# A four-layer image kernel with a selective scan: another split of the scan's units over the engines, wide side steps, a new order

## The diff under test

- `KINDS` is another list: per image 55 units of kind D, 44 P and 29 Z, where there were 58, 48 and 22.
- The passes are taken in another order (direction 0: half 0, 1; direction 1: half 1, 0; and so on), so that two passes that end in the same half follow one another and go on adding in `y_acc`; the copies of `y_acc` for passes 1 and 5 and two of the four identity adds go.
- Silu, softplus, the copy of dt and `dt * u` work on both banks of `work` in one 1024-wide instruction.
- The first moment of the norms 1 to 3 comes from accumulators of the instructions that write the data.
- Units are no longer pinned to places: each engine's plan lists units and side steps in one order. The shifts are new, and the first and last image and the ends have shifts of their own.
- Where the scheduler's TensorE order has a wait of at least 1 us while a y sum is open, zero matmuls into `y_acc` are put in.
- ScalarE issues the stores of the B and C rows instead of SyncE.

```diff
+Z_STEPS = 4
+U_BUFS = 4
-KINDS = ('DPDPZDDDDPZPDPDZ', 'DPDZDPDZDPZPDPDP', 'DDDDDPZPDPPPZDDP', 'DPDPDPZZPPZZDPDP',
-         'DPZPPDPZDPPDZPDP', 'DDDPDPDDPDZZDDPD', 'DPDPDZZPDDDPDZDP', 'DPDPDPZDDPDPZPDP')
+KINDS = ('DPPPZPZDDPDDZDPD', 'DPDZDDPZPDPDZPZP', 'DDDZPDDPDPPZDDDP', 'DPPPDZPPPDZZPPZD',
+         'DDDPPDPPDZPZZPDP', 'DDDPZDPDPZPDDZDD', 'DZPPDZZDPDDDPDZD', 'DZZZDPZDDPDPZZPD')
+def pass_of(d, h):
+    return 2 * d + (h + d) % 2
-    return steps + [step(("silu", of, d, h, c), "A", key(c)) for c in range(2)]
+    return steps + [step(("silu", of, d, h), "A", both(key(0), key(1)))]
+def unit_flows(kind):
...
+    return {"D": [[("b", u) for u in of("D")], [("scan", u) for u in range(UNITS)]],
+            "G": [[("input", u) for u in of("P")], [("prod", u) for u in range(1, UNITS, 2)]],
+            "P": [[("zturn" if kind_of(u) == "Z" else "spread", u) for u in turned], [("sum", u) for u in range(UNITS)]],
+            "A": [[("decay", u) for u in range(UNITS)]]}
...
+        if e == "P" and y_open and t - free["P"] >= WARM_FROM:
+            plan.append((("warm", int((t - free["P"] - .5) / WARM_ONE)), "P", 0, None))
...
-    for p in range(PASSES - 1):
-        f, t, h = p // 4, p // 2 % 2, p % 2
+    for p in TAKES:
+        f, h = p // 4, parts_of(p)[1]
...
-                    ins = act.activation(w, w, ACT.Softplus, bias=kc("dt_b", name[2], name[2] + 1))
+                    ins = act.activation(both_banks(w), both_banks(w), ACT.Softplus, bias=kc("dt_b", name[2], name[2] + 1))
...
-                    ins = act.activation(half(x_old, name[1]), w, ACT.Copy)
+                    c = name[1]
+                    ins = act.activation(half(x_old, c), w, ACT.Copy, accum_out=gn_lanes[:, 1, 2 * c:2 * c + 1])
...
-                    ins = dve.tensor_tensor(half(du[:, h, :], c), w, half(u_conv[:, d % 2, h, :], c), MUL)
+                    ins = dve.tensor_tensor(by_half(du[:, pass_of(d, h) % 2, :]), both_banks(w), by_half(conv_of(d, h, s)), MUL)
...
-                    if n == 5 and d % 2:
+                    if n == 5 and p % 4 == 3:
                         halves(y_acc, kc("ident"), yz[:, d // 2, h, :], False, False)
                     pe.wait_ge(prod_ready, s * PAIRS + u // 2 + 1)
-                    turn(y_acc, ring[:, u % RING, :], n == 0, n == NST - 1).then_inc(sum_done, 1)
+                    turn(y_acc, ring[:, u % RING, :], starts_y(u), ends_y(u)).then_inc(sum_done, 1)
...
+                    elif name[0] == "warm":
+                        for _ in range(name[1]):
+                            mm(y_acc[:, 0:BANK], nothing[:, 0:1].broadcast_to([P, P]), nothing[:, 0:1].broadcast_to([P, BANK]),
+                               False, False)
```

More of the change, by code:

```diff
@@ L44 @@
 PASSES = DIRS * HALVES
+TAKES = (0, 2, 3, 4, 6)
 UNITS = PASSES * NST
@@ L54 @@
 Z_BUFS = 2
+Z_STEPS = 4
+D_BUFS = 2
+U_BUFS = 4
 PARTS = 3
@@ L114, in step, with both, banks_of @@
     return name, e, bank, tuple(after)
+def both(*banks):
+    return ("both", *banks)
+def banks_of(bank):
+    return [] if bank is None else list(bank[1:]) if bank[0] == "both" else [bank]
 def norm(tag, after=()):
     b = ("norm", tag)
-    return [step(("moment", tag, 0), "A", None, after), step(("moment", tag, 1), "A"), step(("group_mean", tag), "P", b),
+    return [step(("moment", tag, i), "A", None, after if i == (tag != "0") else ()) for i in range(tag != "0", 2)] + [
+            step(("group_mean", tag), "P", b),
             step(("group_neg", tag), "A", b), step(("group_eps", tag), "D", b), step(("group_rstd", tag), "G"),
@@ L143, in silu_pair, with conv, gate_z, project @@
             steps += [step((name, d, h, *k, c), "P", key(c), after if not steps else [])]
-    return steps + [step(("silu", of, d, h, c), "A", key(c)) for c in range(2)]
-def operands(d, first=False):
-    steps = []
[L150 to L155, removed]
+    return steps + [step(("silu", of, d, h), "A", both(key(0), key(1)))]
+def conv(d, h):
+    return silu_pair("u", d, h, "conv_in", [(k,) for k in range(TAPS)])
+def gate_z(f, h, after=()):
+    return silu_pair("z", f, h, "z", [()], after)
+def project(d):
+    steps = []
     for c in range(2):
@@ L164, in timestep @@
 def timestep(d, h):
+    b = [("dt", d, h, c) for c in range(2)]
     steps = []
     for c in range(2):
-        b = ("dt", d, h, c)
         parts = [("part", d, 2, c)] if (d, h) != (0, 1) else []
-        steps += [step(("dt_proj", d, h, c), "P", b, parts)]
-        steps += [step((k, d, h, c), e, b) for k, e in (("dt_soft", "A"), ("dt_copy", "A"), ("dt_u", "D"))]
-    return steps
+        steps += [step(("dt_proj", d, h, c), "P", b[c], parts)]
+    return steps + [step((k, d, h), e, both(*b)) for k, e in (("dt_soft", "A"), ("dt_copy", "A"), ("dt_u", "D"))]
 def turn_du(d, h, last=None):
@@ L179, in turn_du @@
         b = ("turn_du", d, h, c)
-        after = [] if c or last is None else [("zmul", last, 1)]
+        after = [] if c or last is None else [("zmul", last, Z_STEPS - 1)]
         steps += [step(("turn_du", d, h, c), "P", b, after), step(("turned_du", d, h, c), "A", b)]
-    return steps if "Z" in KINDS[HALVES * d + h] else []
+    return steps if "Z" in KINDS[pass_of(d, h)] else []
 def turn_y(which, f, h, after=()):
@@ L194, in mix @@
 def mix():
-    steps = [step(("take", "before"), "D", None, [("sum", -1)])] + turn_y("before", 1, 1)
+    steps = [step(("take", "before"), "D", None, [("sum", -1)])] + turn_y("before", 1, 0)
     for c in range(2):
@@ L276, in set_up @@
     return [[step(("zero",), "G")], weights, decays, scales, mixes, circuit]
[L279 to L287, removed]
@@ L288 @@
-UNIT_COST = {"b": 1.26, "scan": 2.32, "spread": .5, "sum": .9, "decay": 1.13, "prod": 4.55, "input": 2.38, "zturn": .95}
+SIDE_COST = {"conv_in": .869, "xproj": .869, "z": .899, "mix": .869, "conv0": .869, "nin": .869, "adjust": .869,
+             "keep0": .869, "keep1": .869, "keep2": .869, "keep3": .869, "turn_y": .444, "turn_du": .444,
+             "turn_b": .222, "rest": .348, "dt_proj": .227, "group_mean": 0.365, "over": .444, "silu": 1.04,
+             "dt_soft": 1.01, "dt_copy": .959, "turned_du": .495, "turned_y": .495, "over_copy": .495,
+             "part": .495, "cb_rows": .556, "moment": 1.071, "add0": .687, "add1": .657, "add2": .606,
+             "norm": 1.161, "group_neg": .111, "group_shift": .212, "h1": .657, "relu2": .626, "result": .576,
+             "mask2": 3.181, "turned_b": .202, "dt_u": 1.126, "take": 1.131, "input2": .591, "prod2": .606,
+             "scan2": 1.151, "ysum2": .616, "outer_h": 1.131, "outer_w": 1.131, "times_x": .591, "taps2": .808,
+             "tapsum2": 1.01, "group_eps": .111, "start2": .04, "turns": .121, "pair": .121, "mlp_b": .141,
+             "round_up": .141, "round_down": .141, "fraction": .141, "angle_b": .121, "xa": .141, "gate_h": .162,
+             "gate_w": .162, "amplitudes": .202, "turn_copy": .202, "tapbias2": .202, "dtbias2": .202,
+             "pad2": .303, "group_rstd": .52, "dta2": 1.015, "du2": .424, "dterm2": .424, "dadd2": .424,
+             "yz2": .424, "zmul": .606, "sums": 3.5, "in2": 1.71, "spread2": 1.065, "unitary": 0.45,
+             "post": 1.79, "angles": 1.71, "gates": 0.56, "mlp1": 0.365, "mlp2": 0.47, "turn": .202,
+             "squeeze": 0.21, "xproj2": .505, "out2": 0.92, "dtproj2": 1.01, "dtsoft2": .303, "zero": 2.525,
+             "fuse": .434, "kron": 1.515, "gate": .172, "bn_rstd": .556, "m1": 2.02, "postw_mask": .353,
+             "dtw": .303, "squeeze_gelu": .303, "silu2": .606, "mlp_gelu": .253, "sine": .505, "decay2": .556,
+             "gate_tanh": .202, "gate_sig": .202, "xa_tanh": .202, "xa_sig": .202, "means": .202, "xcopy2": .202,
+             "probability": .353}
@@ L301, with parts_of @@
 SHIFTS = [
[33 rows of a table removed]
-]
[66 rows of a table added]
+]
+OTHER_SHIFTS = {
+    "begin": [
[11 rows of a table added]
+    ],
+    "first": [
[59 rows of a table added]
+    ],
+    "last": [
[64 rows of a table added]
+    ],
+    "finish": [
[8 rows of a table added]
+    ],
+}
+def pass_of(d, h):
+    return 2 * d + (h + d) % 2
+def parts_of(p):
+    return p // 2, (p + p // 2) % 2
 def unit_of(u):
-    return u // (2 * NST), u // NST % HALVES, u % NST
+    return (*parts_of(u // NST), u % NST)
 def kind_of(u):
@@ L405, in comes_after @@
     if k == "input":
-        return [(("sum", u - RING), 0)] * (u >= RING) + [(("dt_u", d, h, 1), 0)] * (u >= NST and first_of("P", u)) + rows
-    if n or kind == "first" and u == 0:
+        return [(("sum", u - RING), 0)] * (u >= RING) + [(("dt_u", d, h), 0)] * (u >= NST and first_of("P", u)) + rows
+    if n or p % 4 == 2 or kind == "first" and u == 0:
         return [(("prod", u | 1), 0)]
-    return [(("prod", u | 1), 0), (("take", u // NST - 1 if u else "before"), 0)]
+    return [(("prod", u | 1), 0), (("take", p - 1 if u else "before"), 0)]
 def due(op, pace):
@@ L441, in wanted @@
 def wanted(streams, pace, shifts=()):
[L443 removed]
```

(225 more changed lines are left out.)

332 lines of the change are left out of this document (164 added, 168 removed), and 241 rows, old and new, of tables (OTHER_SHIFTS, SHIFTS).

## What the kernel has to compute

```python
uc = silu(causal_conv4(u) + conv_b)             # u, z = split(x @ in_proj_w.T)
dtr, Bt, Ct = split(uc @ x_proj_w.T)            # 8, 16 and 16 columns
dt = softplus(dtr @ dt_proj_w.T + dt_proj_b)
def step(h, inp):                               # over the 1024 tokens
    dt_t, B_t, C_t, u_t = inp
    dA = exp(dt_t[..., None] * A)
    h = dA * h + (dt_t * u_t)[..., None] * B_t[:, None, :]
    return h, einsum('bdn,bn->bd', h, C_t)
y = (ys + uc * Dp) * silu(z)                    # then out_proj
# directions: as is, channels flipped, tokens flipped, both; their mean is taken
```

## Baseline

| | before |
|---|---|
| time, median of 3 runs | 13694.34 us (13693.98 to 13705.42) |
| the profiled execution's own time | 13695.55 us |
| its span | 13693.8 us |
| GpSimd (POOL) busy | 13045.4 us (95%) |
| VectorE (DVE) busy | 12477.9 us (91%) |
| ScalarE (ACT) busy | 11898.3 us (87%) |
| TensorE (PE) busy | 11889.6 us (87%) |
| mean granted TensorE clock | 0.946 |
| GpSimd busy from 0 to 100 us, and from 13560 to 13694 us | 7.28 us and 6.99 us |

### Its profile

The page is one execution under the profiler, slowest core; times in us unless marked ns, Lnnn a source line. Parts: engine busy times, 40 slices in busy tenths (PEclk is TensorE's granted clock), DMA queues, the critical chain, the costliest instruction groups (busy, mean ns, idle before and its releaser), DMA issues.

```text
span 13693.8 us, 182039 instructions
## 1 busy us (share of the span) xinstructions
PE 11889.6 (87%) x67228; PEld 8271.3 (60%) x67228; DVE 12477.9 (91%) x8406; ACT 11898.3 (87%) x18047; POOL 13045.4 (95%) x3978
## 2 busy tenths in 40 slices
PE   7888888888888888888888888888888888888886
PEld 4566666666666666566666566665666666666654
DVE  7899999999999999999999999999999999999985
ACT  6888888888888888888888888888888888888884
POOL 7999999999999999999999999999999999999995
PEclk8999999999999999999999999999999999999997
DMA  5566566656566666566665665655666656666552
GB/s 191 224 226 228 228 224 230 235 224 229 221 235 232 228 228 226 226 230 233 226 230 221 233 231 226 230 226 226 234 230 225 230 223 230 233 227 228 226 213 115
DMA packets 544698, 3067.83 MB, mean 224 GB/s; under 512 B 60378, under 2 KB 60474, under 8 KB 281538
## 3 DMA queue, kind: packets, MB, share of 16 engines
q1 hardware_dynamic: 543810, 3056.18, 59.1%
HBM read 2990.40 MB, written 48.76 MB: 222 GB/s over the span
## 4 chain that ended last, share of the span: by engine, by line
POOL 33%; PE 22%; issue 16%; ACT 13%; DVE 9%; DMA 4%; POOLq 0%; DVEq 0%; SPq 0%; ACTq 0%
POOL ring L983 24%; PE work L1481 10%; POOL ring L966 8%; PE y_acc L1496 7%; DVE ring L1469 6%; ACT ring L1160 3%; ACT L1000 3%; DMA cb_rows_scratch<-stack 2%; PE y_acc L1481 2%; DVE slot L1455 2%; PE slot L1496 1%; DMA b_rows<-cb_rows_scratch 1%; PE slot L1481 1%; ACT slot L1160 1%; ACT z_t L1069 1%
## 5 line engine op out<-in xcount | busy, mean ns | idle before, releaser
L983 POOL TENSOR_TENSOR ring<-ring,c_rows 128x2048 f32<-128x2048 f32 x2048 | 9297.0, 4548 | 392.6 <-DVE ring L1469 375.4
L1469 DVE TENSOR_TENSOR_SCAN ring<-ring,slot 128x1024 f32<-128x1024 f32 x2560 | 5817.8, 2280 | 218.7 <-PE slot L1496 82.3
L1496 PE MATMUL y_acc<-wk,ring 128*128 128x128 f32 x32768 | 4513.7, 284 | 671.7 <-POOL ring L983 656.5
L1496 PEld LDWEIGHTS y_acc<-wk,ring 128*128 128x128 f32 x32768 | 3984.0, 147 | 1506.1 <-POOL ring L983 850.8
L1469 DVE TENSOR_TENSOR_SCAN ring<-slot,ring 128x1024 f32<-128x1024 f32 x1536 | 3495.0, 2276 | 370.4 <-POOL ring L966 266.4
L966 POOL TENSOR_TENSOR ring<-du,b_rows 128x1024 f32<-128x1024 f32 x1536 | 3634.2, 2369 | 64.7 <-DMA b_rows<-cb_rows_scratch 53.3
L1160 ACT ACTIVATE ring<-dt,a_neg 128x1024 f32<-128x1024 f32 x2560 | 2846.2, 1139 | 19.6 <-PE y_acc L1496 9.8
L1000 ACT ACT_TABLE_LOAD x1883 | 2415.9, 1283 | 33.7
L1455 DVE TENSOR_TENSOR slot<-du,slot 128x1024 f32<-128x1024 f32 x1856 | 2246.1, 1210 | 73.5 <-PE slot L1481 71.4
L1481 PE MATMUL work<-h_new,fused 128*128 128x512 f32 x4096 | 1936.5, 603 | 8.6 <-DVE padded L1334 3.1
L1160 ACT ACTIVATE slot<-dt,a_neg 128x1024 f32<-128x1024 f32 x1536 | 1707.1, 1113 | 240.6 <-DVE ring L1469 230.6
(11 more groups left out here) (178 smaller groups left out, 9934.9 us busy)
## 6 DMA issues: line engine op xcount, KB each, us to landing
c_rows<-cb_rows_scratch SPq DMA_DIRECT2D x2048, 1024.0 KB, 4.7
b_rows<-cb_rows_scratch SPq DMA_DIRECT2D x1536, 512.0 KB, 5.6
x_next<-in_x SPq DMA_DIRECT2D x32, 512.0 KB, 5.6
x_new_scratch<-x_next SPq DMA_DIRECT2D x32, 512.0 KB, 7.8
h_old<-h_new SPq DMA_DIRECT2D x32, 512.0 KB, 7.9
x_old<-x_new_scratch SPq DMA_DIRECT2D x32, 512.0 KB, 10.1
out<-x_old SPq DMA_DIRECT2D x32, 512.0 KB, 7.9
cb_rows_scratch<-stack SPq DMA_DIRECT2D x128, 116.0 KB
```

The lines of the kernel that those rows point to most:

```text
L983: pool.tensor_tensor(pair, pair, c_rows[:, k % CB_BUFS, :, :], ALU.mult).then_inc(prod_ready, 1)
L1469: dve.tensor_tensor_scan(slot, a, b, 0.0, MUL, ADD).then_inc(scan_done, 1)
L1496: ins = pe.matmul(chunk(out_t, j), chunk(x, j), kc("ident"), is_transpose=True, start=start and j % (BANK // P) == 0, stop=stop, skip_grou ...
```

## Measured

The edit saved 1.6% of the run time.

| | before | after |
|---|---|---|
| time, median | 13695.65 us (13693.98 to 13705.42, 4 runs) | 13480.08 us (13476.08 to 13489.43, 4 runs) |
| ratio | 1 | 0.984, 95% interval 0.9829 to 0.9852 |
| span of the profiled execution | 13693.8 us | 13475.6 us |
| mean granted TensorE clock | 0.946 | 0.986 |
| one middle image | 419.1 us | 414.3 us |

The kernel became faster by about 216 us. The forecast was 13,340 us with a range up to 13,480 us, so the time came out at the range's upper edge, with some 60% of the gain that was expected.

What follows compares the result with a forecast made beforehand. The prediction took GpSimd, busy 97.3%, as the bound: 304 us less of its work gives 13,390 us, and about 50 us from idle time and the ends gives 13,340 us, range 13,190 to 13,480 us.

Steps and rivals of the forecast that it cites:

- zero matmuls would be worth next to nothing: On TensorE: they run where it would wait, can raise a clock already at 0.95, and get next to nothing.
- the 304 us of GpSimd's work taken away: On GpSimd's path that sets the end: 32 x 9.5 = 304 us, giving 13,390 us if its idle time stays.
- 9.5 were forecast: On GpSimd, per image: four inputs of 2.373 us fewer, 9.5 us; the 64 products stay.
- ScalarE could carry seven more Z units: On ScalarE: seven more Z units add 17.8 us of copies per image, yet it stays below GpSimd's new 397.5 us.
- up to 379 had been allowed: ScalarE's work per image: 371 + 17.8 - 10 = at most 379 us, after savings from wide steps, moments and table loads.
- the freer orders: Units no longer pinned to places: should take a little of GpSimd's 11.3 us idle time per image.
- about 50 us for the ends and the middle's idle time together: First and last image, some tens of microseconds, plus a little of GpSimd's idle time: about 50 us for both.

## Review

### Why the forecast gain was too large, and what made the gain

The main cause of the measured gain is the zero matmuls, which keep TensorE's granted clock up. With them alone taken out of the changed kernel, it took 13,697 us, 1.0 times the time of before (0.999 to 1.0009), and the granted clock was back at 0.947 from 0.986. The zeros added to the kernel before alone gave a ratio of 0.9943 and a clock of 0.973. So they account for the whole gain in the new order, and 0.6% in the old; the rest of the change is worth 0.0% without them and about 1.0% with them.

The mechanism is a round, not a busy engine. GpSimd was busy for as long with the zeros as without them; what changed is how long it waited. Each unit holds one of eight slots of a ring of buffers from its decay or its input to its y sum (TensorE's adding of the unit's result), and GpSimd's inputs in the new order often wait for that sum. Where TensorE had waited a little, the trace without zeros shows the granted clock at 0.54 for 7.2 us, sums of 1.72 instead of 1.04 us, and GpSimd standing still for 4.88 us for the slot. Per image GpSimd waited 11.8 us for sums without the zeros and 6.3 us with them, and an image took 7.2 us less with them. Most of the added wait lies at stretches of the lower clock: waits for sums of 118 us overlap one without the zeros, of 1.7 us with them, over 28 images. In the old order the inputs hardly waited for sums, 6.6 us over 28 images, which fits that the zeros gave less there.

The Trainium skill, "TensorE: Matmul & The Clock Gate", Part 1 (The HAM clock gate), says that a gate before the array lets the full 2.4 GHz through only when TensorE has been busy of late, and 1.2 GHz otherwise. The runs agree: the mean granted clock went from 0.947 to 0.986 by nothing but zero matmuls put into waits.

Point by point:

- That zero matmuls would be worth next to nothing, since TensorE isn't the bound, was the first step that failed. TensorE's busy share, 88%, said nothing on what the length of one of its sums does to the round of the slots. Taking them out cost 1.6%, the whole gain.
- That the 304 us of GpSimd's work taken away would lie on the path that sets the end was the second failed step, and for a like reason, a busy share read as a price. The work did go: GpSimd's busy time per image fell by 9.3 us where 9.5 were forecast. But the image got only 4.87 us shorter, zeros included, and GpSimd's idle time rose from 11.6 to 16.0 us. Cutting four inputs of an image short in the kernel before, with its order kept, 261 us of GpSimd's work, took only 72 us off the time; the same cut in the changed kernel took 0.8%, some 110 us. A busy share of 97% was not a price of 1 us for 1 us.
- The Trainium skill, "Perfetto Trace Analysis", section Identifying the Most-Contended Engine, advises finding the bottleneck engine by its occupancy and working on it first. Here that names GpSimd, the fullest engine in every searched order, and the cuts show that its time counted for a quarter to less than half.
- That ScalarE could carry seven more Z units held: with half of the copies of 14 units left out, 17.8 us per image, the kernel took 13,481 us, the same. Its table loads fell from 59 to 46 per image, and 13 x 1.283 = 16.7 us pay for nearly all of the copies. With the wide steps ScalarE's busy time per image even fell, from 371.8 to 367.4 us, where up to 379 had been allowed.
- That the freer orders would take a little of GpSimd's idle time in the middle images was wrong in its sign. Over 28 images the waits of GpSimd's products for scans shrank from 285.0 to 97.2 us, 10.2 to 3.5 us per image, but inputs moved to places where their slot or their row wasn't ready: new waits of 6.3 us for sums and 5.2 us for the DMA per image. Loading the rows one pair earlier removed the latter and gained 47 us of the 168 that they make over the run; the wait for sums took over most of the rest.
- At the ends some 72 us were gained, where the forecast had allowed about 50 us for the ends and the middle's idle time together. With the zeros left out the ends still gained 56 us, while a middle image was then 2.4 us longer than before; so most of the ends' gain does not need the zeros. Which of the other parts brought it was not tested.
- That the time came out at the edge of the forecast range was in good part luck. All that the forecast counted gave together 0.0% without the zeros; the time came there only with the zeros, which it put at nothing.

What stays open is which of the remaining parts, the split of the units or the order with its wide steps, makes the 1.0% that appears once zeros are in both orders. About half of it, 72 us, lies at the first and last image and the ends; the other half is 2.7 us per middle image (416.9 us with the zeros alone, 414.3 with the whole change). A part of that may still be the clock, which the zeros raised to 0.973 in the old order and to 0.986 in the new. Without the searched order, zeros included, the kernel took 14,915 us with the new split and 14,836 us with the old, so the new split gained nothing in that poor order; an order searched for the old split was not tried with the new steps.

### What to carry to other kernels

In a pipeline whose engines hand slots round in a ring, don't price a saved microsecond at one microsecond because its engine is the fullest: cut some of that engine's work short in the old kernel first, which here, in an unchanged order, showed 0.27 for 1. Look at the granted clock of TensorE even where TensorE is not the bound; if it dips at short waits and others wait for its results, matmuls with zeros into an accumulation that is open anyway can bring it back; here they took TensorE 170 of 3,000 us and gained 0.6% in one order and 1.6% in the other. Test each part of a change of many parts both ways, taken out of the new and put into the old kernel, since their gains need not add.

### What the runs showed of the hardware

In the changed kernel without the zeros TensorE was busy for 88% of the span, and its mean granted clock was only 0.947; about 90 matmuls of 128x512 zeros per image, 170 us of 3,000 in the trace, brought it to 0.986. The same step of sixteen 128x128 matmuls, the product of `diag_d` and `u_conv`, took 3.76 us in a stretch at 0.54 and 1.95 us at 1.00.
